# Step 1 of a conv, dense and LoRA kernel: the spread of sample 3's maximum goes from tile 22 to tile 18, VectorE reads it at the end of the step, and the low halves of Y of sample 2 go from GpSimd to VectorE

## The chip, the core and the metric

One core of a Trainium2 chip runs the whole program. Its engines are TensorE (PE, matmuls, with its weight loads as PEld), VectorE (DVE), ScalarE (ACT) and GpSimd (POOL), and SyncE (SP), which issues most of the DMAs. They run side by side, each through its own list of instructions in order, and are held together by semaphores: an instruction may wait until a counter has reached a value, and may raise one when it is done. The metric is the device time of one execution in microseconds (us).

## What is computed

x is 32 samples of 128 channels by 2048 positions, float32. For every sample a grouped convolution (4 groups, 9 taps) is computed with a bias and a term from cond_128; its result goes through a dense layer of 2048 by 2048 and, for some samples, a LoRA product of rank 16 whose adapter depends on the sample; the result is added to x.

```python
def conv(x, c, weight, c_weight, bias):
    out = lax.conv_general_dilated(x, weight, (1,), [(4, 4)], feature_group_count=4)
    return out + einsum('nd,od->no', c, c_weight)[:, :, None] + bias[None, :, None]

def ffn(x, weight, bias, lora_A, lora_B, starts):
    y = einsum('bsd,od->bso', x, weight) + bias
    seg = searchsorted(starts, arange(B), side='right') - 1
    a = clip(seg - 1, 0, 2)
    lo = einsum('bsr,bor->bso', einsum('bsd,brd->bsr', x, lora_A[a]), lora_B[a])
    return y + where((seg > 0)[:, None, None], lo, 0)

out = x + ffn(conv(x, cond_128, ...), ...)
```

## The kernel before

The float32 operands are split: each is scaled by a power of two and written as a high half and a low half in float16, and a product is made of three float16 products (high by high, high by low, low by high). X is the input of the convolution, Y its output and the input of the dense layer. W, the dense weights, stays in on-chip memory in both halves.

Samples 0 and 1 are prepared differently, while the weights arrive. From sample 1 on there is one step per sample n: step 1 is unrolled, steps 2 to 29 are a loop of two steps a turn, 30 and 31 are unrolled again. In step n TensorE makes the dense product of sample n in 32 tiles: tiles 0 to 15 for output chunks 0 and 1, tiles 16 to 31 for chunks 2 and 3. A tile of the second half is three pairs of matmuls (L1011, L1013, L1017). Between tiles, at numbers written out in the code, it runs the four groups of the next sample's convolution, conv(n+1, g) at L991 (in step 1 behind tiles 15, 20, 24 and 27), the transposition of T for the LoRA product (L1053, in step 1 behind tile 25) and the LoRA products (L1071, in step 1 behind tiles 30 and 31). Step n+1 begins by waiting for all four low halves of its Y (yl_ready), for the selected LoRA matrix (asel_ready) and for chunks 0 and 1 of sample n to be read out (evac).

One group g of the next sample passes through four engines. VectorE makes four sums and differences of X (combine_x, L654 to L656); ScalarE their high half (high_x, L438); VectorE their low half (low_x, L660); TensorE convolves (conv); ScalarE brings one half of the result from the accumulators (scale_y, L445), for which the low half of the group before must be done (yl_ready); VectorE puts both together and transposes (conv_out, L676 to L679, transposed in L668); ScalarE makes the high half of Y (high_y, L458). The low half (low_y) is made by VectorE in all later steps (L687), and in step 1 by GpSimd (L374), where VectorE's low_y returns at once. conv(n+1, g) waits for low_x of its group and for the transposition of the group before it.

The scale of X of a sample needs the largest magnitude over all partitions. VectorE makes the maximum of each partition (x_max, L612). In the loop GpSimd then makes the maximum over partitions. For sample 3, in step 1, another way is taken: VectorE writes the 128 maxima on a diagonal (spread, L622), TensorE multiplies it by a matrix of ones (spread_max, L1026, behind tile X3_AT), which puts all maxima in every partition, and VectorE takes the maximum of each row (gather_max, L627). In step 1 VectorE does this read between conv_out(2,0) and stack_t(1) (L757 to L779, which prepares the LoRA operand of sample 1), and computes the scales from it in x_scales (L636 to L643) at the end of the step. The result of the spread lies in the same accumulator bank as the transposed T.

GpSimd also gathers the LoRA rows of each sample with an indirect DMA (gather_b, L404 and L406). For sample 1 it does so ahead of its low halves of sample 2, for sample 2 behind them. SyncE moves inputs and outputs; residual inputs and stores wait for evac, loads of X for c_ready.

Of the kernel before, what the change touches and what calls it, by code (L numbers as in the profile page):

```python
# [35 lines left out]
GROUPS, TAPS, PAD = 4, 9, 4  # L36
# [46 lines left out]
def build(nc, xq_d, xr_d, wt_d, g_d, pack_d, la_d, lb_d, starts_d, bscr_d, table_d, out_d):  # L83
    from contextlib import ExitStack

    with ExitStack() as ctx:
# [6 lines left out]
        def sem(name):  # L93
            return ctx.enter_context(nc.semaphore(name))
# [66 lines left out]
        def xcol(par):  # L161
            return XB + 2 * par
# [52 lines left out]
        tt_done = sem("tt_done")  # L215
# [21 lines left out]
        SPREAD_W = [1, 3, 4, 5]  # L237
        SPREAD_X1 = 2
        SPREAD_X3 = 6
        X3_AT = 22  # L240

        def sums(j):

# [26 lines left out]
        def transposed(n, g):  # L270
            if isinstance(n, int) and n == 0:
                return yt_first[:, :, g * GC:(g + 1) * GC]
            buf = yy_mem[:, 3 * J:4 * J] if isinstance(n, int) and n == 1 and g % 2 == 1 else yt32
            return buf.rearrange("p (k c) -> p k c", c=GC)
# [79 lines left out]
        @block.gpsimd  # L354
        def _(pool):
            nc.gpsimd.memset(zero[:], 0.0)
            nc.gpsimd.memset(ones[:], 1.0)
            nc.gpsimd.memset(t_stack[:], 0.0).then_inc(pool_init, 1)

            done = [0]  # L360

            def all_max(out, src):

                pool.wait_ge(pmax_ready, done[0] + 1)
                nc.gpsimd.partition_all_reduce(out, src, P, RMAX).then_inc(amax_ready, 1)
                done[0] += 1

            def col(k):
                all_max(amax[:, k:k + 1], pmax[:, k:k + 1])

            def low_y(n, par, g):

                pool.wait_ge(yh_ready, 4 * (n - 1) + g + 1)
                nc.gpsimd.tensor_tensor(yt[:, par, 1, :, g * GC:(g + 1) * GC], transposed(n, g),  # L374
                                        yt[:, par, 0, :, g * GC:(g + 1) * GC], ALU.subtract).then_inc(yl_ready, 1)

            col(GX)
            all_max(cmax[:, 1, :], cmax[:, 0, :])
            col(AX_)

            pool.wait_ge(s_braw, 16)
            nc.gpsimd.tensor_copy(b_part[:, 0, :], b_raw).then_inc(pool_chain, 1)
            pool.wait_ge(pool_chain, 1)
            nc.gpsimd.tensor_tensor(b_raw, b_raw, b_part[:, 0, :], ALU.subtract).then_inc(pool_chain, 1)
            pool.wait_ge(pool_chain, 2)
            nc.gpsimd.tensor_copy(b_part[:, 1, :], b_raw).then_inc(pool_chain, 1)
            pool.wait_ge(pool_chain, 3)
            nc.gpsimd.tensor_tensor(b_part[:, 2, :], b_raw, b_part[:, 1, :], ALU.subtract).then_inc(b_parts, 1)
            for g in range(GROUPS):
                low_y(1, 1, g)  # L390
            pool.wait_ge(s_bscr, 16)
            nc.gpsimd.memset(bst[:].bitcast(F32), 0.0).then_inc(bst_zero, 1)
            col(xcol(0))
            def spread_x_max(n, par):
                c = xcol(par)
                pool.wait_ge(pmax_ready, n + X_PMAX)
                nc.gpsimd.tensor_tensor(xmax[:], pmax[:, c:c + 1], zero[:], ALU.add)
                nc.gpsimd.drain()
                nc.gpsimd.partition_all_reduce(amax[:, c:c + 1], xmax[:], P, RMAX).then_inc(amax_ready, 1)

            def gather_b(n):

                pool.wait_ge(out_done, 4 * n)
                nc.gpsimd.tensor_copy(row_n[:], row_i[:, bass.ds(n, 1)])  # L404
                nc.gpsimd.drain()
                pool.indirect_dma_start(bsel[:], None, table_d,  # L406
                                        bass.IndirectOffsetOnAxis(ap=row_n[:], axis=0)).then_inc(s_bsel, 16)

            pool.wait_ge(rows_ready, 1)
            pool.wait_ge(s_table, 16)  # L410
            pool.wait_ge(s_store[1], 16)
            gather_b(1)
            for g in range(GROUPS):
                low_y(2, 0, g)

            def step(n, par, warm=False):
                if warm or n > 1:
                    gather_b(n)
                if warm or 1 < n < N - 2:
                    spread_x_max(n, par)  # L420

            steps(pool, step)
# [165 lines left out]
        def _(dve):  # L588
            count = [0, 0]

            def link(ins):
                ins.then_inc(dve_chain, 1)
                count[1] += 1

            def settle():
                dve.wait_ge(dve_chain, count[0] + count[1])
# [27 lines left out]
            def gather_max(c, k):  # L624

                dve.wait_ge(spread_done, k)
                link(nc.vector.tensor_reduce(amax[:, c:c + 1], spread_ps, AX.X, ALU.max))  # L627
                settle()

            def x_scales(n, par, arrived):  # L630
                c = xcol(par)
                dve.wait_ge(amax_ready, arrived)
                if isinstance(n, int) and n == 1:
                    gather_max(c, SPREAD_X1)

                link(nc.vector.scalar_tensor_tensor(amax[:, c + 1:c + 2], amax[:, c:c + 1], cw[:, 0:1],  # L636
                                                    cmax[:, 1, bass.ds(n, 1)], ALU.mult, ALU.add))
                settle()
                link(scale_of(c, 2))
                settle()  # L640
                link(nc.vector.scalar_tensor_tensor(es[:, par:par + 1], inv[:, c:c + 1], scl[:, c + 1:c + 2],
                                                    inv[:, GX:GX + 1], ALU.mult, ALU.mult))
                nc.vector.tensor_scalar(yb[:, par, :], ctxb[:, :, bass.ds(n, 1)].rearrange("p g n -> p (g n)"),  # L643
                                        scl[:, c + 1:c + 2], None, ALU.mult).then_inc(sc_ready, 1)
# [35 lines left out]
                settle()  # L680
                transpose_y(n, g)

            def low_y(n, par, g, first):
                if first:
                    return
                dve.wait_ge(yh_ready, 4 * (n - 1) + g + 1)
                nc.vector.tensor_tensor(yt[:, par, 1, :, g * GC:(g + 1) * GC], transposed(n, g),  # L687
                                        yt[:, par, 0, :, g * GC:(g + 1) * GC], ALU.subtract).then_inc(yl_ready, 1)
# [207 lines left out]
            def step(n, par, warm=False):  # L896
                nxt = 1 - par
                first = not warm and n == 1
                more = warm or n < N - 1
                ahead = warm or n < N - 2  # L900
                if not first:
                    chunk_out(n - 1, nxt, 2)
                    chunk_out(n - 1, nxt, 3)
                if more:
                    combine_x(n + 1, nxt, 1)

                if more:
                    low_x(n + 1, nxt, 1)
                    if first:
                        x_max(n + 2, par)  # L910
                        spread(xcol(par))
                    conv_out(n + 1, nxt, 0)
                    if first:
                        gather_max(xcol(par), SPREAD_X3)
                        stack_t(n, par)
                    combine_x(n + 1, nxt, 2)
                    low_y(n + 1, nxt, 0, first)
                    if ahead and not first:
                        x_max(n + 2, par)
                    low_x(n + 1, nxt, 2)  # L920
                    conv_out(n + 1, nxt, 1)
                if not first:
                    stack_t(n, par)
                if more:
                    combine_x(n + 1, nxt, 3)
                    low_y(n + 1, nxt, 1, first)
                    low_x(n + 1, nxt, 3)
                    conv_out(n + 1, nxt, 2)
                    low_y(n + 1, nxt, 2, first)
                    select_a(n + 1)  # L930
                if ahead and not first:
                    x_scales(n + 2, par, n + X_PMAX)
                if more:
                    conv_out(n + 1, nxt, 3)
                chunk_out(n, par, 0)
                chunk_out(n, par, 1)
                if more:
                    low_y(n + 1, nxt, 3, first)
                if first:
                    x_scales(n + 2, par, X_PMAX + 1)  # L940
                if ahead:
                    combine_x(n + 2, par, 0)
                    low_x(n + 2, par, 0)
# [16 lines left out]
        def _(pe):  # L960
# [113 lines left out]
            def step(n, par, warm=False):  # L1074
# [10 lines left out]
                for i in range(2 * KT):  # L1085
# [5 lines left out]
                    if more and i in convs:  # L1091
                        conv(n + 1, convs.index(i))
                    if first and i == X3_AT:
                        spread_max(SPREAD_X3)
# [90 lines left out]
```

## Time and profile before

| | |
|---|---|
| median of 3 runs | 1609.91 us (1608.29 to 1610.82) |
| the profiled execution | 1609.26 us |
| its span on the core | 1607.4 us |
| mean granted clock of TensorE | 0.998 of full speed |
| TensorE busy | 1585.7 us, 99% of the span |
| VectorE busy | 1026.5 us, 64% |
| ScalarE busy | 379.3 us, 24% |
| GpSimd busy | 118.7 us, 7% |

The profile is of one execution. The span is the time from the first to the last recorded instruction on the core; the execution's own time is 1.86 us longer. A granted clock of 1.00 is TensorE's higher level, 2.4 GHz, and 0.50 the lower, 1.2 GHz. A step of the loop takes some 48 us; step 1, which the change touches, ends at 156 us of the span.

### The profile page before, as it was taken

To read this page: it belongs to the slowest core of one execution; us is meant where nothing else is said; L and a number is where in the kernel's file an instruction comes from. 1 tells how busy PE (TensorE), PEld (TensorE's weight loads), DVE (VectorE), ACT (ScalarE), POOL (GpSimd) and SP (SyncE) were. 2 spreads that over 40 slices of the span, in tenths; PEclk is the share of its full clock that TensorE was granted. 3 is DMA by queue.
4 is the path that set the end of the run, shared out by engine and by line. 5 is a ranking of instruction groups with operands and counts; after the bars stand their busy time and mean duration, and the time that the engine had idled before them with its cause. 6 is when DMAs were issued, how large, how long until landed. Compare 5 with 4: busy or idle time off the path is not lost.

```text
span 1607.4 us, 23380 instructions
## 1 busy us (share of the span) xinstructions
PE 1585.7 (99%) x8828; PEld 809.9 (50%) x8828; DVE 1026.5 (64%) x2017; ACT 379.3 (24%) x486; POOL 118.7 (7%) x142
## 2 busy tenths in 40 slices
PE   7998999999999999999999999999999999999998
PEld 5544555555555555555555555555555555555554
DVE  7886666657665667565666665666665666666651
ACT  4772221212221212221212221222121222221210
POOL 2102000000000000000000000000000000000000
PEclk9999999999999999999999999999999999999999
DMA  9432122211122211122211222211222211222110
GB/s 399 168 120 80 72 93 92 91 62 56 65 91 91 91 56 59 67 91 91 91 52 56 75 91 91 91 52 52 78 91 91 91 52 53 78 91 91 66 57 35
DMA packets 32965, 139.39 MB, mean 87 GB/s; under 512 B 4144, under 2 KB 6448, under 8 KB 27824
## 3 DMA queue, kind: packets, MB, share of 16 engines
q1 hardware_dynamic: 27904, 121.69, 20.4%
q0 software_dynamic: 4464, 16.25, 3.6%
q10 hardware_dynamic: 576, 1.16, 0.2%
q8 instruction: 13, 0.21, 0.1%
q14 instruction: 8, 0.07, 0.0%
HBM read 103.36 MB, written 35.73 MB: 87 GB/s over the span
## 4 chain that ended last, share of the span: by engine, by line
PE 96%; DVE 2%; ACT 1%; issue 1%; DMA 0%; DVEq 0%; SPq 0%; ACTq 0%
PE out_ps L1011 27%; PE out_ps L1017 27%; PE out_ps L1013 27%; PE conv_ps L991 10%; PE out_ps L1071 2%; PE conv_ps L980 1%; PE out_ps L1044 1%; PE t_ps L1004 0%; ACT wst L508 0%; DMA xq<-in_xq 0%; DVE wst L714 0%; PE t_ps L1006 0%; ACT conv_ps L498 0%; DVE wbound L696 0%; PE t_ps L1107 0%
## 5 line engine op out<-in xcount | busy, mean ns | idle before, releaser
L1011 PE MATMUL out_ps<-wst,yt_mem 128*128 128x512 f16 x1984 | 589.7, 379 | 0.8 <-DVE yy_mem L724 0.8
L1013 PE MATMUL out_ps<-wst,yt_mem 128*128 128x512 f16 x1984 | 590.1, 379 | 0.0
L1017 PE MATMUL out_ps<-wst,yt_mem 128*128 128x512 f16 x1984 | 589.0, 378 | 0.0
L676 DVE SCALAR_TENSOR_TENSOR yy_mem<-yy_mem,yb 128x256 f32<-128x256 f32 x240 | 105.7, 482 | 363.6 <-ACT yy_mem L445 363.6
L1013 PEld LDWEIGHTS out_ps<-wst,yt_mem 128*128 128x128 f16 x1984 | 192.3, 97 | 235.8 <-issue 0.6
L1017 PEld LDWEIGHTS out_ps<-wst,yt_mem 128*128 128x128 f16 x1984 | 158.4, 97 | 175.9 <-issue 0.4
L1011 PEld LDWEIGHTS out_ps<-wst,yt_mem 128*128 128x128 f16 x1984 | 160.7, 97 | 155.0 <-issue 1.2
L660 DVE SCALAR_TENSOR_TENSOR xsp<-yy_mem,scl,xsp 128x1024 f16<-128x1024 f32 x120 | 153.8, 1282 | 97.1 <-ACT xsp L438 97.1
L445 ACT ACTIVATE yy_mem<-conv_ps,es 128x512 f32<-128x512 f32 x120 | 82.4, 687 | 544.8 <-PE conv_ps L991 543.5
L438 ACT ACTIVATE xsp<-yy_mem,scl 128x1024 f16<-128x1024 f32 x120 | 137.8, 1148 | 290.5 <-DVE yy_mem L656 290.5
L991 PE MATMUL conv_ps<-xsp,g_sp 128*128 128x256 f16 x1440 | 177.9, 274 | 6.7 <-DVE yy_mem L668 6.7
L991 PEld LDWEIGHTS conv_ps<-xsp,g_sp 128*128 128x128 f16 x1440 | 136.6, 98 | 42.8 <-issue 7.2
L458 ACT ACTIVATE yt_mem<-yy_mem 128x512 f16<-128x512 f32 x124 | 78.1, 630 | 302.8 <-DVE yy_mem L668 302.8
L724 DVE SCALAR_TENSOR_TENSOR wst<-out_ps,oinv,wst 128x512 f32<-128x512 f32 x124 | 86.0, 735 | 21.0 <-PE out_ps L1071 21.0
L668 DVE STREAM_TRANSPOSE yy_mem<-yy_mem 128x512 f32<-128x512 f32 x124 | 88.1, 711 | 7.5 <-ACT yy_mem L453 3.4
L679 DVE SCALAR_TENSOR_TENSOR yy_mem<-conv_ps,es,yy_mem 128x512 f32<-128x512 f32 x120 | 90.1, 751 | 4.3
L687 DVE TENSOR_TENSOR yt_mem<-yy_mem,yt_mem 128x512 f16<-128x512 f32 x116 | 79.5, 686 | 20.2 <-ACT yt_mem L458 20.2
L1004 PE MATMUL t_ps<-asel,yt_mem 128*128 128x32 f16 x496 | 89.0, 179 | 0.0
L1006 PE MATMUL t_ps<-asel,yt_mem 128*128 128x16 f16 x496 | 85.1, 172 | 0.0
L654 DVE TENSOR_TENSOR yy_mem<-xq 128x512 f32<-128x512 f32 x120 | 81.1, 676 | 0.0
L1004 PEld LDWEIGHTS t_ps<-asel,yt_mem 128*128 128x128 f16 x496 | 48.2, 97 | 58.9
L1006 PEld LDWEIGHTS t_ps<-asel,yt_mem 128*128 128x128 f16 x496 | 47.4, 96 | 59.3
(109 smaller groups left out, 827.2 us busy)
## 6 DMA issues: line engine op xcount, KB each, us to landing
xq<-in_xq SPq DMA_DIRECT2D x32, 1026.5 KB, 6.7
wst<-in_xr SPq DMA_DIRECT2D x62, 512.0 KB, 3.8
out<-wst SPq DMA_DIRECT2D x62, 512.0 KB, 3.0
wst<-in_wt SPq DMA_DIRECT2D x8, 2048.0 KB, 31.4
b_rows_table<-bst SPq DMA_DIRECT2D x1, 1536.0 KB, 6.2
bst<-b_parts_scratch SPq DMA_DIRECT2D x18, 64.0 KB, 2.7
xsp<-in_g SPq DMA_DIRECT2D x1, 768.0 KB, 5.5
b_parts_scratch<-bst SPq DMA_DIRECT2D x1, 588.0 KB, 15.9
```

Of the source, the lines that this page charges most:

```text
L438: nc.scalar.activation(xsp[:, g % 2, 0], comb, ACT.Identity, scale=scl[:, xcol(par):xcol(par) + 1]).then_inc(xh_ready, 1)
L660: nc.vector.scalar_tensor_tensor(xsp[:, g % 2, 1], comb, scl[:, xcol(par):xcol(par) + 1], xsp[:, g % 2, 0], ALU.mult, ALU.subtract).then_i ...
L668: nc.vector.transpose(transposed(n, g), conv_buf(n, g).rearrange("p (k c) -> p k c", c=GC)).then_inc(yt_ready, 1)
L676: link(nc.vector.scalar_tensor_tensor(ys[:, i * PAIRS:(i + 1) * PAIRS], yt32[:, 0:PAIRS], b, yt32[:, PAIRS:J], ALU.add, op))
L679: link(nc.vector.scalar_tensor_tensor(ys, conv_ps[:, 0, :], es[:, par:par + 1], ys, ALU.mult, ALU.add))
L724: nc.vector.scalar_tensor_tensor(both, out_ps[:, c, :], oinv[:, par, c:c + 1], both, ALU.mult, ALU.add).then_inc(evac, 1)
L991: last = nc.tensor.matmul(conv_ps[:, c // 2, (c % 2) * PAIRS:(c % 2 + 1) * PAIRS], g_sp[:, gp, c, g, :], xsp[:, g % 2, xp, c, :], start=(i ...
L1004: return nc.tensor.matmul(t_ps[:, 0:2 * RANK], yh, asel[:, k].rearrange("p s r -> p (s r)"), start=(k == 0), stop=False)
L1006: return nc.tensor.matmul(t_ps[:, 0:RANK], yl, asel[:, k, 0, :], start=False, stop=(k == KT - 1))
L1011: nc.tensor.matmul(out_ps[:, c, :], yh, w_part(c, k, 0), start=(k == 0), stop=False)
L1013: nc.tensor.matmul(out_ps[:, c, :], yh, w_part(c, k, 1), start=False, stop=False)
L1017: nc.tensor.matmul(out_ps[:, c, :], yl, w_part(c, k, 0), start=False, stop=False)
```

## The change

Three things change, all in step 1. TensorE runs the spread of sample 3's maximum behind tile 18 in place of tile 22. VectorE no longer reads its result ahead of stack_t(1) but in x_scales(3), at the end of the step, after a wait for the transposition of T of sample 1 (tt_done). And the four low halves of Y of sample 2 are made by VectorE, at the places in its order where the loop makes them: the first behind combine_x(2,2), the second behind combine_x(2,3), the third behind conv_out(2,2), the fourth behind chunk_out(1,0) and chunk_out(1,1); GpSimd's four are taken out.

```diff
--- before.py
+++ after.py
@@ -237,7 +237,7 @@
         SPREAD_W = [1, 3, 4, 5]
         SPREAD_X1 = 2
         SPREAD_X3 = 6
-        X3_AT = 22
+        X3_AT = 18
 
         def sums(j):
 
@@ -410,8 +410,6 @@
             pool.wait_ge(s_table, 16)
             pool.wait_ge(s_store[1], 16)
             gather_b(1)
-            for g in range(GROUPS):
-                low_y(2, 0, g)
 
             def step(n, par, warm=False):
                 if warm or n > 1:
@@ -632,6 +630,9 @@
                 dve.wait_ge(amax_ready, arrived)
                 if isinstance(n, int) and n == 1:
                     gather_max(c, SPREAD_X1)
+                if isinstance(n, int) and n == 3:
+                    dve.wait_ge(tt_done, 2)
+                    gather_max(c, SPREAD_X3)
 
                 link(nc.vector.scalar_tensor_tensor(amax[:, c + 1:c + 2], amax[:, c:c + 1], cw[:, 0:1],
                                                     cmax[:, 1, bass.ds(n, 1)], ALU.mult, ALU.add))
@@ -680,9 +681,7 @@
                 settle()
                 transpose_y(n, g)
 
-            def low_y(n, par, g, first):
-                if first:
-                    return
+            def low_y(n, par, g):
                 dve.wait_ge(yh_ready, 4 * (n - 1) + g + 1)
                 nc.vector.tensor_tensor(yt[:, par, 1, :, g * GC:(g + 1) * GC], transposed(n, g),
                                         yt[:, par, 0, :, g * GC:(g + 1) * GC], ALU.subtract).then_inc(yl_ready, 1)
@@ -911,10 +910,9 @@
                         spread(xcol(par))
                     conv_out(n + 1, nxt, 0)
                     if first:
-                        gather_max(xcol(par), SPREAD_X3)
                         stack_t(n, par)
                     combine_x(n + 1, nxt, 2)
-                    low_y(n + 1, nxt, 0, first)
+                    low_y(n + 1, nxt, 0)
                     if ahead and not first:
                         x_max(n + 2, par)
                     low_x(n + 1, nxt, 2)
@@ -923,10 +921,10 @@
                     stack_t(n, par)
                 if more:
                     combine_x(n + 1, nxt, 3)
-                    low_y(n + 1, nxt, 1, first)
+                    low_y(n + 1, nxt, 1)
                     low_x(n + 1, nxt, 3)
                     conv_out(n + 1, nxt, 2)
-                    low_y(n + 1, nxt, 2, first)
+                    low_y(n + 1, nxt, 2)
                     select_a(n + 1)
                 if ahead and not first:
                     x_scales(n + 2, par, n + X_PMAX)
@@ -935,7 +933,7 @@
                 chunk_out(n, par, 0)
                 chunk_out(n, par, 1)
                 if more:
-                    low_y(n + 1, nxt, 3, first)
+                    low_y(n + 1, nxt, 3)
                 if first:
                     x_scales(n + 2, par, X_PMAX + 1)
                 if ahead:
```

## Rows read from the trace of the kernel before

**Rows 1.** Page: busy us, share, instructions of each engine; below, one group's row

```profile
PE 1585.7 (99%) x8828; PEld 809.9 (50%) x8828; DVE 1026.5 (64%) x2017; ACT 379.3 (24%) x486; POOL 118.7 (7%) x142
...
L458 ACT ACTIVATE yt_mem<-yy_mem 128x512 f16<-128x512 f32 x124 | 78.1, 630 | 302.8 <-DVE yy_mem L668 302.8
```

**Rows 2.** Waits of TensorE, whole run: us in total, times, longest us

```profile
PE conv_ps L991 <- DVE yy_mem L668: 6.7, 1, 6.7
```

**Rows 3.** Windows: us, busy us per engine, PEclk, DMA share, GB/s

```profile
98.00:100.00 2.00, 1.24 (x7) 0.63 (x8) 2.00 (x3) 1.56 (x3) 0.00 (x0) 1.00 0.28 113
...
140.00:142.00 2.00, 0.35 (x2) 0.28 (x3) 1.96 (x4) 0.46 (x1) 0.00 (x0) 0.50 0.00 0
```

**Rows 4.** Timeline of step 1: start us, us, instruction, [idle before, releaser]

```profile
122.40 0.29 DVE L622 TENSOR_SCALAR diag<-eye,pmax 128x128 f32<-128x128 f32 x1
...
125.24 1.29 POOL L406 DMA_INDIRECT bsel<-b_rows_table,row_n  x1 [0.89 <-issue]
...
131.96 0.39 PE L1026 MATMUL tt_ps<-diag,ones 128*128 128x128 f32 x2
...
132.39 0.29 DVE L627 TENSOR_REDUCE amax<-tt_ps 128x1 f32<-128x128 f32 x1 [7.38 <-PE tt_ps L1026]
...
133.48 0.59 PE L1011 MATMUL out_ps<-wst,yt_mem 128*128 128x512 f16 x2
...
134.36 0.68 DVE L654 TENSOR_TENSOR yy_mem<-xq 128x512 f32<-128x512 f32 x1
...
135.01 1.38 POOL L374 TENSOR_TENSOR yt_mem<-yy_mem,yt_mem 128x512 f16<-128x512 f32 x1 [8.48 <-issue]
...
135.30 1.38 DVE L656 TENSOR_TENSOR yy_mem<-xq 128x256 f32<-128x256 f32 x1
...
137.77 0.67 ACT L445 ACTIVATE yy_mem<-conv_ps,es 128x512 f32<-128x512 f32 x1
...
137.90 1.28 DVE L660 SCALAR_TENSOR_TENSOR xsp<-yy_mem,scl,xsp 128x1024 f16<-128x1024 f32 x1 [1.22 <-ACT xsp L438]
...
139.10 0.87 DVE L676 SCALAR_TENSOR_TENSOR yy_mem<-yy_mem,yb 128x256 f32<-128x256 f32 x2
...
140.79 0.71 DVE L668 STREAM_TRANSPOSE yy_mem<-yy_mem 128x512 f32<-128x512 f32 x1
...
141.65 2.72 PE L991 MATMUL conv_ps<-xsp,g_sp 128*128 128x256 f16 x12 [6.71 <-DVE yy_mem L668]
...
146.19 0.22 PE L1053 MATMUL tt_ps<-eye,t_stack 128*128 128x128 bf16 x1
...
146.24 0.60 PE L1011 MATMUL out_ps<-wst,yt_mem 128*128 128x512 f16 x2
...
148.45 0.31 DVE L734 TENSOR_SCALAR asel<-a_sp,lmask 128x512 f16<-128x512 f16 x1
...
148.83 1.47 PE L991 MATMUL conv_ps<-xsp,g_sp 128*128 128x256 f16 x12
...
149.59 1.52 DVE L740 SCALAR_TENSOR_TENSOR asel<-a_sp,lmask,asel 128x512 f16<-128x512 f16 x1
...
154.03 0.59 PE L1071 MATMUL out_ps<-bsel,tt 128*128 128x512 bf16 x2
...
154.44 1.41 DVE L724 SCALAR_TENSOR_TENSOR wst<-out_ps,oinv,wst 128x512 f32<-128x512 f32 x2 [0.65 <-PE out_ps L1071]
...
156.19 0.60 PE L1011 MATMUL out_ps<-wst,yt_mem 128*128 128x512 f16 x2
```

**Rows 5.** Timeline of VectorE in the loop, 200 to 204 us

```profile
200.58 1.37 DVE L724 SCALAR_TENSOR_TENSOR wst<-out_ps,oinv,wst 128x512 f32<-128x512 f32 x2
201.87 0.68 DVE L687 TENSOR_TENSOR yt_mem<-yy_mem,yt_mem 128x512 f16<-128x512 f32 x1
...
203.40 0.42 DVE L656 TENSOR_TENSOR yy_mem<-xq 128x256 f32<-128x256 f32 x1
```

**Rows 6.** All 31 instructions of line L406, GpSimd's gather: time to landing

```profile
DMA to landing us min/median/max: 5.0/6.5/7.8
```

## The prediction

> **What bounds the kernel now.** I read the busy shares first: TensorE is busy for 99% of the span [rows 1], so time can be won only where TensorE stands still or runs slowly, and work on another engine counts only through such a place. Next the list of who waited for whom, for TensorE alone: the longest wait in the whole run is one of 6.7 us, at the convolution matmuls L991 for VectorE's transposition L668 [rows 2]. The steady loop has no entry in that list; step 1 is the place. The windows around it say the rest: while TensorE stands the granted clock falls to 0.50, the lower of its two levels, 1.2 GHz [rows 3]. So the wait costs twice, once as idle time and once in the matmuls after it.
>
> Last the timeline of step 1, in order of time [rows 4]. VectorE has been idle for 7.38 us, since 125.01, when L627 reads the spread maximum at 132.39, because TensorE runs the spread matmul L1026 only after tile 22, at 131.96. Behind that read stand, in VectorE's fixed order, stack_t, combine_x(2,2), low_x(2,2) and conv_out(2,1), whose transposition ends at 140.79 + 0.71 = 141.50. conv(2,2) starts at 141.65; TensorE would have been there at 134.78 (tile 24 starts at 133.48, a tile takes 1.30: 146.24 to 148.83 is two).
>
> **What TensorE needs without any wait.** From 134.78: conv(2,2), tile 25, the transposition of T, tiles 26 and 27, conv(2,3), tiles 28 to 30, the LoRA product, tile 31, the LoRA product, and step 2 begins. 148.83 to 154.03 is conv(2,3) and three tiles, 5.20, so a convolution takes TensorE 5.20 - 3 x 1.30 = 1.31. The transposition of T takes 0.05 (146.19 to 146.24), and the first LoRA product to the start of step 2 2.16 (154.03 to 156.19). Sum: 134.78 + 1.31 + 1.30 + 0.05 + 2.59 + 5.20 + 2.16 = 147.39. The trace has 156.19, so 8.80 us are lost in this stretch: about 6.87 between 134.78 and 141.65, and 1.93 at the low clock (141.65 to 146.19 is 4.54 for work that takes 2.61).
>
> **Part 1: the spread at tile 18.** It stays one matmul of 0.22 us beside its tile (131.96 to 133.48 less 1.30), moved and not added. Going back from 133.48 over five tiles, conv(2,1) and the spread, tile 18 ends at 133.48 - 6.50 - 1.31 - 0.22 = 125.45. The diagonal that it needs is written at 122.40 + 0.29 = 122.69 [rows 4]: 2.8 us in hand, so TensorE doesn't wait there. Cost nothing; with that cover gone it would be TensorE's idle time.
>
> **Part 2: the read goes into x_scales at the end of the step.** It removes the 7.38 us from VectorE and puts L627's 0.29 behind low_y(2,3). The added wait for tt_done is met long before: T is transposed right after tile 25, some ten us earlier. Queued behind the read are x_scales(3), combine_x(3,0) and low_x(3,0), whose taker is conv(3,0) after tile 7 of step 2; those eight tiles, at 1.30 or more, are 10.4 us, and 0.29 and low_y's 0.68 are what these steps come later by. Cost nothing; without that cover it would be 0.97.
>
> **Part 3: low_y on VectorE.** It adds four instructions of 0.68 each, like those of the loop [rows 5], 2.7 us of VectorE, and removes four of GpSimd (1.38 in the one shown, [rows 4]). GpSimd's gather of sample 1's LoRA rows stays ahead of where these were and is moved past nothing; the next gather, queued behind them before, waits for out_done and is not earlier than that. SP's queue is unchanged. GpSimd's operation also held VectorE up: L656 took 1.38 beside it [rows 4] and 0.42 alone [rows 5].
>
> **The new order, walked through** [rows 4 and 5]. VectorE is free at 125.01. stack_t takes 132.39 to 134.36 less the read, 1.68: 126.69. combine_x(2,2) takes 0.94 to L656 and 0.42 for it, 1.36: 128.05. ScalarE's high half of X follows; before low_x VectorE waits 1.22, and low_y(2,0) (0.68) fits into that: low_x from 129.27 to 130.55. Meanwhile TensorE ends tile 20 at 125.45 + 0.22 + 2.60 = 128.27, conv(2,1) ends at 129.74 (1.47 for the twelve), scale_y(2,1) (0.67) at about 130.45. So conv_out(2,1) runs from 130.55 for 2.40 (139.10 to 141.50) to 132.95, and TensorE can have it 0.15 later (141.50 to 141.65), at 133.10. It comes at 134.78: no wait, 1.7 us in hand.
>
> The next one: combine_x(2,3) to 134.31, low_y(2,1) in the following gap, low_x from 135.53 to 136.81; conv(2,2) ends at 134.78 + 1.47 = 136.25, scale_y(2,2) at 136.97 with a hand-over; conv_out(2,2) to 139.37; TensorE may start at 139.52 and comes at 140.03 (134.78 + 1.31 + 1.30 + 0.05 + 2.59). No wait, but only 0.5 us in hand. This is the tightest place.
>
> Then VectorE waits for the high half (0.63, [rows 1]), does low_y(2,2) to 140.72, and select_a, at most the 2.66 of the trace (148.45 to 149.59 + 1.52), to 143.38. conv(2,3) ends at 141.50, so conv_out(2,3) isn't held: it ends at 145.78 at the latest. L740's 1.52 lies beside a GpSimd operation too, so up to 0.96 of it, by the example of L656, goes away: 144.8 to 145.8.
>
> **What is late next.** Step 2 needs all four low halves. The fourth now stands on VectorE behind the two chunk_out of sample 1, where GpSimd had made it beside them. The LoRA product comes at 147.39 - 2.16 = 145.23, chunk_out starts 0.41 later (154.03 to 154.44), at 145.64, and two chunk_out and a low_y take 1.97 (200.58 to 201.87 + 0.68): 147.61, at TensorE 147.76. That is 0.37 after 147.39, a new short wait; with the late end of select_a 0.5. A pause of such size left the clock alone before: in the window with 0.76 us of idle TensorE the clock is 1.00 [rows 3]. I take 0.37 and no clock; the bounds are 0 (low_y hidden) and 0.5.
>
> **Sum.** Step 2 starts at 147.76 in place of 156.19: 8.43 less. The steps behind it are unchanged and TensorE waits nowhere in them, so nothing gives it back. The profiled execution took 1609.26 (span 1607.4 and 1.86 around it): 1609.26 - 8.43 = 1600.8. The median of the three runs shown is 0.65 above the profiled one, which gives 1601.5 from there; I name 1601.2, between the two.
>
> **A resource that the trace of before doesn't show.** In before VectorE was idle while GpSimd's indirect DMA for sample 1 (issued at 125.24) was prepared; now it works on through that stretch. In the trace the 31 gathers land 5.0 to 7.8 us after issue [rows 6], and 30 of them lie in steps in which VectorE works on (64% of the span, [rows 1]); TensorE needs this one at 145.23, 20.0 us after issue. So I cost it at nothing; the bounds are 0 and the third rival below. The Trainium skill, page "SBUF — State Buffer", section "SBUF: two separate sides", speaks against the change here: GpSimd writes the descriptors of its own DMAs through the port pair that it shares with VectorE, and while VectorE holds the pair the DMA starves; the page has one go from about 620 to about 3100 ns. By that ratio an estimate for this gather is five times 6.5, a landing about 32 us after issue, and TensorE would stand for 12 us. The 30 gathers of the later steps, at 7.8 us or less, don't bear that out.
>
> **Rivals.**
> *First, the forecast:* all convolutions fed in time, a short wait at the start of step 2. 1600.5 (no wait) to 1601.0 against the profiled run. Chance 0.78.
>
> *Second, the wait shrinks and moves to conv(2,3).* The 0.5 us in hand there is small. If combine_x and select_a keep the lengths that they have in before (0.96 more at each combine_x, so that the slowing wasn't GpSimd's), conv(2,3) waits 1.92 - 0.5 = 1.4 us and the entry of step 2 up to 0.8 us more: about 1603. For it: several hand-overs in a row, each assumed at its best. Against it: L656 takes 0.42 wherever no GpSimd operation is beside it. Chance 0.15.
>
> *Third, the other side: the gather starves.* VectorE now has hardly a gap from 125.01 until it waits for the LoRA product at about 145. If GpSimd can prepare its DMA only from then on and needs its own 8.48 us (the idle of L374 behind L406, [rows 4]) and a landing of 6.5, the rows come at 159.9, and TensorE stands for 14.7 us; with the 1.93 for the clock 1609.3 - 8.8 + 16.6 = 1617. It decides from a landing about 27 us after issue (20.0 and 8.8 less the clock's 1.9); short of that the time is between the forecast and no change. Against it: the 30 gathers of the later steps. Chance 0.07, of which 0.03 near no change. This is the case that the Trainium skill's page "SBUF — State Buffer", section "SBUF: two separate sides", speaks for.
>
> That the change doesn't do what it says I leave out: each engine's order is written out by hand, so the read and the low halves are where the code puts them.
>
> **Numbers.** Predicted 1601.2. Range 1599.2 to 1604.5: the low end is 1600.5 less the 1.3 us by which runs of the same kernel differ from their middle (1608.29 to 1610.82), the high end the second rival's 1603 with as much above it. 0.2% (3.2 us) is about what a measurement of this kernel can tell from no change. Faster by more than that 0.93 (the first two), within 0.03, slower 0.04.
>
> **What would show it.** Right: no wait of L991 in TensorE's list, a new one of about 0.4 us at L1011 for VectorE's low_y; the clock at 1.00 from 134 to 148; the spread at about 125.5; low_x(2,2) from about 129.3; step 2's first matmul at about 147.8; four GpSimd subtractions in place of eight. The second rival shows as a wait at L991 near 140. The third shows as a wait of L1071 for the gather. The forecast is wrong if step 2 starts later than about 150, or if TensorE's list has a new wait in the loop.

## The result, and the profile after

The changed kernel takes 1600.76 us (median of 4 runs, 1600.57 to 1601.13); the kernel before took 1609.94 (median of 4, the three shown ahead and one more, 1608.29 to 1610.82). The ratio is 0.9946, 95% interval 0.9934 to 0.9959. The profiled execution took 1601.13 with a span of 1599.3, where before it was 1609.26 and 1607.4.

The list of what TensorE waited for, whole run of the changed kernel, has no convolution L989 (the former L991) waiting for VectorE any more; the 6.7 us of [rows 2] are gone. A new entry stands at the end, for VectorE's low half L686. (Columns: us in total, times, longest us.)

```profile
PE t_ps L962 <- DMA bsel<-in_pack: 6.0, 1, 6.0
PE out_ps L1042 <- DVE yt_mem L669: 1.5, 1, 1.5
PE tt_ps L1024 <- DVE diag L620: 1.1, 1, 1.1
PE out_ps L1009 <- DVE yy_mem L723: 0.8, 1, 0.8
...
PE out_ps L1009 <- DVE yt_mem L686: 0.2, 1, 0.2
```

The windows of step 1 answer to [rows 3] (columns: from:to, the length, then busy us of PE, PEld, DVE, ACT and POOL, PEclk, DMA share, GB/s). TensorE is busy throughout until it lacks 0.18 us between 146 and 148, and the granted clock stays at 1.00, where it had been 0.50 between 140 and 142.

```profile
134.00:136.00 2.00, 2.00 (x15) 1.32 (x14) 1.39 (x4) 1.15 (x1) 0.00 (x0) 1.00 0.00 0
...
140.00:142.00 2.00, 2.00 (x17) 1.46 (x15) 1.57 (x3) 0.71 (x3) 0.00 (x0) 1.00 0.00 0
...
146.00:148.00 2.00, 1.82 (x9) 0.61 (x7) 2.00 (x4) 0.00 (x0) 0.00 (x0) 1.00 0.00 0
```

The timeline of step 1 of the changed kernel answers to [rows 4] (start us, us, instruction, [idle before, releaser]):

```profile
120.56 1.47 PE L989 MATMUL conv_ps<-xsp,g_sp 128*128 128x256 f16 x12
...
125.20 0.19 DVE L756 TENSOR_SCALAR oinv<-inv 128x4 f32<-128x4 f32 x1
...
125.75 0.39 PE L1024 MATMUL tt_ps<-diag,ones 128*128 128x128 f32 x2
...
128.23 0.68 DVE L686 TENSOR_TENSOR yt_mem<-yy_mem,yt_mem 128x512 f16<-128x512 f32 x1
...
132.50 0.71 DVE L669 STREAM_TRANSPOSE yy_mem<-yy_mem 128x512 f32<-128x512 f32 x1
...
135.05 1.47 PE L989 MATMUL conv_ps<-xsp,g_sp 128*128 128x256 f16 x12
...
138.98 0.71 DVE L669 STREAM_TRANSPOSE yy_mem<-yy_mem 128x512 f32<-128x512 f32 x1
...
140.30 1.47 PE L989 MATMUL conv_ps<-xsp,g_sp 128*128 128x256 f16 x12
...
145.91 1.41 DVE L723 SCALAR_TENSOR_TENSOR wst<-out_ps,oinv,wst 128x512 f32<-128x512 f32 x2 [0.67 <-PE out_ps L1069]
147.22 0.59 PE L1069 MATMUL out_ps<-bsel,tt 128*128 128x512 bf16 x2
147.24 0.68 DVE L686 TENSOR_TENSOR yt_mem<-yy_mem,yt_mem 128x512 f16<-128x512 f32 x1
...
148.06 0.60 PE L1009 MATMUL out_ps<-wst,yt_mem 128*128 128x512 f16 x2 [0.24 <-DVE yt_mem L686]
```

stack_t (L756) follows VectorE's transposition without the 7.38 us of idle time; conv(2,2) starts at 135.05 with its transposition done since 133.21, conv(2,3) at 140.30 with 140.30 - (138.98 + 0.71 + 0.15) = 0.46 in hand (0.15 is the hand-over from the transposition to TensorE, 141.50 to 141.65 in [rows 4]); step 2 starts at 148.06. This execution was 0.28 later than that of before already at conv(2,0) (120.56 against 120.28, from the timeline of before), so I measure every kernel below from the start of conv(2,0) to the first dense matmul of step 2. That is 148.06 - 120.56 = 27.50; before it was 156.19 - 120.28 = 35.91. The difference is 8.41 us. From step 2 to the end of the span both take the same, 1607.4 - 156.19 = 1451.2 and 1599.3 - 148.06 = 1451.2: nothing was given back.

### The profile page after: what moved, and what is told of

The parts are those of the page before. It is cut to its first block, busy times and chain, and to the rows that moved or that the text cites. A ratio compares the mean times of both kernels' runs of the same rounds, so it can differ in the third digit from the quotient of the medians.

```text
span 1599.3 us, 23378 instructions
## 1 busy us (share of the span) xinstructions
PE 1584.5 (99%) x8828; PEld 810.0 (51%) x8828; DVE 1027.1 (64%) x2021; ACT 379.4 (24%) x486; POOL 112.9 (7%) x138
## 4 chain that ended last, share of the span: by engine, by line
PE 96%; DVE 2%; ACT 1%; issue 1%; DMA 0%; DVEq 0%; SPq 0%; ACTq 0%
PE out_ps L1009 27%; PE out_ps L1015 27%; PE out_ps L1011 27%; PE conv_ps L989 10%; PE out_ps L1069 2%; PE conv_ps L978 1%; PE out_ps L1042 1%; PE t_ps L1002 0%; ACT wst L506 0%; DVE wst L713 0%; DMA xq<-in_xq 0%; PE t_ps L1004 0%; ACT conv_ps L496 0%; DVE wbound L695 0%; PE t_ps L1105 0%
## 5 line engine op out<-in xcount | busy, mean ns | idle before, releaser
L989 PE MATMUL conv_ps<-xsp,g_sp 128*128 128x256 f16 x1440 | 176.6, 272 | 0.0
L989 PEld LDWEIGHTS conv_ps<-xsp,g_sp 128*128 128x128 f16 x1440 | 136.2, 97 | 35.3
L686 DVE TENSOR_TENSOR yt_mem<-yy_mem,yt_mem 128x512 f16<-128x512 f32 x120 | 82.3, 685 | 20.9 <-ACT yt_mem L456 20.9
```

What stands on the lines that cost most here:

```text
L989: last = nc.tensor.matmul(conv_ps[:, c // 2, (c % 2) * PAIRS:(c % 2 + 1) * PAIRS], g_sp[:, gp, c, g, :], xsp[:, g % 2, xp, c, :], start=(i ...
```

## Experiments

The theory with which I began the experiments, T: conv(2,2) had two late feeds, and each hid the other: the read of the spread, which held VectorE to 132.4, and GpSimd's first low half, which started only at 135.0. Rivals: the read alone made the wait (S), or GpSimd's low halves alone (L). The table sums up all runs; the last column is the stretch just defined, from each run's timeline. The kernel before, run beside each group, had medians of 1609.61 (e1 to e4), 1610.23 (e5 to e8), 1608.90 (e9) and 1609.08 (e10), and each ratio below is to the one beside it; medians of different groups compare no closer than that, the stretch does.

| kernel | median us (range) | conv(2,0) to step 2, us |
|---|---|---|
| before, first four runs | 1609.94 (1608.29 to 1610.82) | 35.91 |
| changed | 1600.76 (1600.57 to 1601.13) | 27.50 |
| e1: late read, GpSimd's low halves | 1606.96 (1606.13 to 1607.70) | 33.67 |
| e2: low halves moved, read as before | 1608.91 (1608.39 to 1609.54) | 34.68 |
| e3: changed, spread at tile 22 | 1601.12 (1600.64 to 1601.35) | 27.50 |
| e4: changed, read ahead of stack_t | 1601.22 (1601.02 to 1601.69) | 27.75 |
| e5: only the first low half moved | 1600.86 (1600.42 to 1601.81) | 27.09 |
| e6: only the first three moved | 1600.21 (1599.84 to 1600.59) | 27.10 |
| e7: changed, LoRA behind tile 29 | 1600.47 (1600.04 to 1600.95) | 27.09 |
| e8: changed, beside e5 to e7 | 1600.89 (1600.66 to 1601.74) | 27.50 |
| e9: e1 with the gather second | 1601.09 (1600.70 to 1601.94) | 27.95 |
| e10: e1 with an early switch | 1602.02 (1601.38 to 1603.12) | 28.69 |

**e1, the spread and the read alone.** Against the changed kernel:

```diff
             gather_b(1)
+            for g in range(GROUPS):
+                low_y(2, 0, g)
...
             def low_y(n, par, g):
+                if isinstance(n, int) and n == 2 and g in range(GROUPS):
+                    return
```

> Parts 1 and 2 of the change alone: spread behind tile 18, read in x_scales; GpSimd keeps the four low halves of sample 2. Theory T (two late feeds, one hiding the other): GpSimd's first low half still starts 8.48 us behind its gather, at about 135.0, and ends at 136.4; ScalarE's L445 for group 1 waits for it, conv_out(2,1) takes 2.40 from 137.1, so conv(2,2) starts at about 139.7 in place of 134.8: a wait of about 4.9 us, the clock falls again, and of the 8.4 us only about 2.0 are won: 1607.3 to 1608 us. Rival S (the late read alone made the wait): no wait at L991, about 1600.5 us.

The time is 1606.96, ratio 0.9983 (0.9974 to 0.9993), and conv(2,2) waits 4.64 us. The timeline of e1:

```profile
134.97 1.14 POOL L374 TENSOR_TENSOR yt_mem<-yy_mem,yt_mem 128x512 f16<-128x512 f32 x1 [8.53 <-issue]
...
136.20 0.69 ACT L445 ACTIVATE yy_mem<-conv_ps,es 128x512 f32<-128x512 f32 x1 [7.07 <-POOL yt_mem L374]
136.93 0.88 DVE L679 SCALAR_TENSOR_TENSOR yy_mem<-yy_mem,yb 128x256 f32<-128x256 f32 x2 [6.48 <-ACT yy_mem L445]
...
139.49 2.72 PE L993 MATMUL conv_ps<-xsp,g_sp 128*128 128x256 f16 x12 [4.64 <-DVE yy_mem L671]
```

The rows are one chain: GpSimd's low half, ScalarE, VectorE, TensorE. With the read gone, GpSimd's late start is what TensorE waits for. S is out: the read alone wins 35.91 - 33.67 = 2.24 of the 8.41.

**e2, the low halves alone.** Against the changed kernel:

```diff
-        X3_AT = 18
+        X3_AT = 22
...
-                if isinstance(n, int) and n == 3:
-                    dve.wait_ge(tt_done, 2)
-                    gather_max(c, SPREAD_X3)
...
                     if first:
+                        gather_max(xcol(par), SPREAD_X3)
                         stack_t(n, par)
```

> Part 3 alone: VectorE makes the four low halves of sample 2; spread behind tile 22 and read ahead of stack_t(1) as before. Theory T: VectorE still stands until 132.4 for the spread; what goes is the 0.96 us by which GpSimd held L656 up, and behind the wait the fourth low half costs 0.4 at the start of step 2. The wait of L991 is 5.8 to 6.0 us, 0.5 us won in all: 1609.3 us, no change that can be told. Rival L (GpSimd's late low halves alone made the wait): about 1600.8 us.

```profile
141.53 2.72 PE L987 MATMUL conv_ps<-xsp,g_sp 128*128 128x256 f16 x12 [5.75 <-DVE yy_mem L666]
```

The time is 1608.91, ratio 0.9997 (0.9987 to 1.0006), no change that the times tell. The wait is 5.75, just below the 5.8 to 6.0 expected, but the stretch is shorter by 35.91 - 34.68 = 1.23, not 0.5; the rest is the clock, which came back sooner (last section). L is out. The parts alone win 2.24 and 1.23, together 8.41: what each takes away lies mostly under the other.

**e3, the spread back behind tile 22.** The changed kernel with X3_AT = 22.

> The whole change but for the spread, which stays behind tile 22; the read is in x_scales at the end. Theory T: VectorE no longer waits for the spread in mid-step, so its place is of no account; the same as the changed kernel, 1600.8 us. Rival P (the earlier tile is what helps): the read or something behind it is late, 1602 us or more.

1601.12, ratio 0.9948 (0.9932 to 0.9965), and 27.50 us in the stretch, to the hundredth that of the changed kernel. With the read at the end, the tile of the spread is of no account.

**e4, the read back ahead of stack_t.** Spread behind tile 18.

```diff
-                if isinstance(n, int) and n == 3:
-                    dve.wait_ge(tt_done, 2)
-                    gather_max(c, SPREAD_X3)
...
                     if first:
+                        gather_max(xcol(par), SPREAD_X3)
                         stack_t(n, par)
```

> The whole change but for the read, which stays ahead of stack_t(1); the spread is behind tile 18. Theory T: VectorE waits about 0.9 us for the spread and takes 0.3 for the read, so its chain runs 1.2 us later; conv(2,2) has 1.7 us in hand and doesn't wait, conv(2,3) has 0.5 (0.8 with VectorE's own pause there) and waits about 0.4: 1601.2 us. Rival P2 (nothing in this stretch is that tight): no wait at L991, 1600.8 us. Rival Q (the order on VectorE decides, not the tile): most of the gain is lost, 1605 us or more.

The timeline of e4:

```profile
126.48 0.29 DVE L625 TENSOR_REDUCE amax<-tt_ps 128x1 f32<-128x128 f32 x1 [0.90 <-PE tt_ps L1022]
...
137.97 0.22 PE L1049 MATMUL tt_ps<-eye,t_stack 128*128 128x128 bf16 x1
...
140.00 0.71 DVE L666 STREAM_TRANSPOSE yy_mem<-yy_mem 128x512 f32<-128x512 f32 x1
...
140.86 1.47 PE L987 MATMUL conv_ps<-xsp,g_sp 128*128 128x256 f16 x12
```

VectorE waits 0.90 and reads; conv(2,2) is in time, and conv(2,3) starts at 140.86, 0.15 after the transposition, where TensorE would have been at 137.97 + 0.05 + 2.59 = 140.61. So it waits 0.25 us (0.4 expected) and the stretch is 27.75, 0.25 longer than that of the changed kernel. conv(2,3) is the tight place, and it is tight by about what the prediction says. With the low halves moved, the earlier tile alone serves nearly as well as the late read alone (e3): either takes most of the wait off VectorE.

**e5 to e8: which low halves, and the wait at step 2.** e5 leaves groups 1 to 3 on GpSimd, e6 group 3 only, and VectorE leaves these out; e7 runs the first LoRA product behind tile 29; e8 is the changed kernel beside them.

```diff
             gather_b(1)
+            for g in (1, 2, 3):        (e6: (3,))
+                low_y(2, 0, g)
...
-([15, 20, 24, 27], 25, 30) if first
+([15, 20, 24, 27], 25, 29) if first    (e7)
```

> The changed kernel with only the first low half (group 0) on VectorE; GpSimd keeps groups 1 to 3. Theory T: of the four moves only this one takes work off the path, because GpSimd's first one is held 8.5 us behind its gather; the second is needed only at about 136.3 and GpSimd can start it at 135.0. No wait at L991 near 134.8, at most 0.3 us near 140, and none at the start of step 2, where GpSimd makes the fourth beside chunk_out. From the start of conv(2,0) to the start of step 2 27.1 to 27.4 us (27.50 in the changed kernel, 35.91 before): 1600.4 us. Rival V (all four have to go, since GpSimd's slow subtractions hold VectorE up each time): 1602 us or more, with a wait of 1 us or more at L991.

> The changed kernel with the fourth low half back on GpSimd. Theory T: the wait of 0.41 at the start of step 2 is this one instruction standing behind two chunk_out on VectorE; beside them on GpSimd it is done before they are, and the wait goes: conv(2,0) to step 2 27.1 us, 1600.35 us. Rival W (the wait is for chunk_out itself, or GpSimd's subtraction slows chunk_out): 27.5 us or more, 1600.8 us.

> The changed kernel with the first LoRA product of step 1 behind tile 29 in place of 30. Theory T: chunk_out may start 1.3 us earlier, at the end of conv_out(2,3), so the fourth low half is done by about 147.3 and the wait of 0.41 at the start of step 2 goes: conv(2,0) to step 2 27.1 us, 1600.35 us. Rival W: the gathered rows or T aren't there a tile earlier and the LoRA product waits: 1601 us or more.

> The changed kernel itself, on the same chip as the three others: 1600.8 us, 27.50 us from conv(2,0) to step 2, for a comparison of 0.4 us that different chips or hours would blur.

All three have 27.09 or 27.10 us in the stretch and no entry of the low half in TensorE's list; e8 has 27.50 again. The timeline of e7, the last LoRA product and step 2 behind it without a pause:

```profile
146.17 0.68 DVE L686 TENSOR_TENSOR yt_mem<-yy_mem,yt_mem 128x512 f16<-128x512 f32 x1
...
146.94 0.59 PE L1069 MATMUL out_ps<-bsel,tt 128*128 128x512 bf16 x2
147.37 0.60 PE L1009 MATMUL out_ps<-wst,yt_mem 128*128 128x512 f16 x2
```

So the new wait is 27.50 - 27.09 = 0.41, it is the fourth low half behind the two chunk_out, and it goes if that half is made beside them (e6) or if they start earlier (e7). V is out: moving the first low half alone brings the whole gain. The medians follow for e6 and e7 (0.68 and 0.42 under e8's 1600.89), not for e5 (0.03 under it); four tenths of a us is too little for these times to settle, the stretch in one trace of each does. Of all kernels run, e6 has the lowest median, ratio to before 0.9940 (0.9926 to 0.9953); the intervals of e5, e7 and e8 overlap it.

**e9, GpSimd's first low half ahead of its gather.** I held the pause of 8.5 us in front of GpSimd's first subtraction for something that follows the gather. Against e1:

```diff
+            low_y(2, 0, 0)
             gather_b(1)
-            for g in range(GROUPS):
+            for g in range(1, GROUPS):
                 low_y(2, 0, g)
```

> As the first of these runs (spread behind tile 18, read in x_scales, GpSimd keeps all four low halves), but GpSimd makes the first low half ahead of its gather and the other three behind it. Theory T (GpSimd's pause of 8.5 us belongs to the change from the gather to a subtraction): the first low half is done at about 127, conv(2,2) doesn't wait; the pause now falls between the gather (about 128 to 129.3) and the second low half, which starts at about 137.8 and ends at 139.0; conv(2,3) waits about 2.3 us; GpSimd makes the fourth beside chunk_out, so step 2 starts without a wait, 29.4 us after conv(2,0): 1602.7 us. Rival G (GpSimd's first subtraction after a long pause starts late whatever stands ahead of it): conv(2,2) still waits 4.6 us, 1607 us.

Neither forecast came: conv(2,2) doesn't wait, conv(2,3) waits 0.70, and the time is 1601.09. The timeline of GpSimd in e9:

```profile
126.45 1.16 POOL L374 TENSOR_TENSOR yt_mem<-yy_mem,yt_mem 128x512 f16<-128x512 f32 x1 [21.15 <-ACT yt_mem L459]
127.55 0.19 POOL L404 COPY row_n<-row_i 128x1 int32<-128x1 int32 x1
128.63 1.34 POOL L406 DMA_INDIRECT bsel<-b_rows_table,row_n  x1 [0.88 <-issue]
135.06 1.17 POOL L374 TENSOR_TENSOR yt_mem<-yy_mem,yt_mem 128x512 f16<-128x512 f32 x1 [5.09 <-ACT yt_mem L459]
```

The second low half starts behind the gather as soon as ScalarE has its input (134.34 + 0.63 = 134.97), with no pause of its own. T's reading of the pause falls; its two late feeds stay. What changed place is a pair of GpSimd's queue records that belong to L374. In e9 and in the kernel before:

```profile
L374 POOLq MODIFY_POOL_CONFIG  x2: 82/82/83, 105.2 to 105.3; - x2
```

```profile
L374 POOLq MODIFY_POOL_CONFIG  x2: 37/37/37, 126.6 to 126.7; - x2
```

In e9 they stand at 105, right behind GpSimd's maximum over partitions; in the kernel before at 126.6, when L374's turn came behind the gather. A pause of 8.5 us from 105.3 on would end at about 113.8, in GpSimd's idle time, so e9 cannot show it. The new theory, C: GpSimd changes its configuration at the first tensor_tensor behind a maximum over partitions, in program order.

**e10, the switch made early.** Against e1 (one addition that nothing uses):

```diff
             col(xcol(0))
+            nc.gpsimd.tensor_tensor(xmax[:], zero[:], zero[:], ALU.add)
```

> As the first of these runs (spread behind tile 18, read in x_scales, GpSimd keeps all four low halves behind its gather), with one GpSimd addition of 128x1 zeros into a scratch column put in right behind its maximum over partitions at 103.4 us. Theory C (the pause of 8.5 us is a change of GpSimd's configuration at the first tensor_tensor behind a maximum over partitions, shown by the MODIFY_POOL_CONFIG records, and not a price of the gather): the change now falls into GpSimd's idle time from 104.7 on; the first low half starts right behind the gather, at about 126.6; conv(2,2) doesn't wait, conv(2,3) waits 0.5 to 1 us because GpSimd still holds up single VectorE operations; 1601 us. Theory T as held before the last run (the pause belongs to a subtraction behind a gather): the first low half starts at 135.0, conv(2,2) waits 4.6 us, 1607 us.

```profile
103.75 1.30 POOL L365 PARTITION_ALL_REDUCE amax<-pmax  x1 [39.70 <-DVE pmax L613]
112.08 0.27 POOL L394 TENSOR_TENSOR xmax<-zero 128x1 f32<-128x1 f32 x1 [7.03 <-issue]
...
125.59 1.29 POOL L407 DMA_INDIRECT bsel<-b_rows_table,row_n  x1 [0.89 <-issue]
126.92 1.17 POOL L374 TENSOR_TENSOR yt_mem<-yy_mem,yt_mem 128x512 f16<-128x512 f32 x1
```

```profile
L394 POOLq MODIFY_POOL_CONFIG  x2: 83/83/83, 105.0 to 105.0; - x2
```

C holds: the pause, 7.03 here, stands in front of the addition (L394), the records now belong to it and L374 has none, and the first low half follows the gather at 126.92. conv(2,2) doesn't wait; 1602.02, 4.94 less than e1 in the medians and 33.67 - 28.69 = 4.98 in the stretch. conv(2,3) waits 1.44, more than the 0.5 to 1 expected, because GpSimd holds VectorE up twice, by more than I had thought:

```profile
126.23 1.90 DVE L773 TENSOR_TENSOR t_f<-t_f,t_stack 128x16 f32<-128x16 f32 x1
...
135.62 1.38 DVE L660 TENSOR_TENSOR yy_mem<-xq 128x256 f32<-128x256 f32 x1
```

The same instruction took 0.17 in the changed kernel (L768 there); here it ends at 128.13, with GpSimd's subtraction (126.92 + 1.17 = 128.09). L660 took 0.42 earlier in the same run (at 129.55), with nothing of GpSimd beside it.

## Why the prediction was right, and where it was not

*The place and the size of the loss.* 8.80 us against TensorE's own path, of which 6.87 idle and 1.93 at the low clock: the kernels without a late feed (e5, e6, e7) take 27.09 to 27.10 in the stretch, 35.91 - 27.09 = 8.82. Right. (The prediction's 5.20 - 3 x 1.30 is 1.30 and not 1.31; with the tile at 2.59 / 2 it is 1.31. The high end of its range, 1603 and as much above, would be 1604.3. Neither matters.)

*The cause of the wait.* Here the prediction told half. It named one late feed, the read of the spread. That GpSimd's first low half, which stood at 135.01 in [rows 4], would by itself have kept conv(2,2) waiting isn't in it; the low halves come in only as work added to VectorE and as what had held L656 up. By its account the read was the loss, and e1 shows the read alone to be worth 2.24 of the 8.41. The forecast came out because the change took both feeds away and the walk through the new order was made with both gone; that it did not have to tell one from the other is luck.

*The walk through the new order.* It gave conv(2,2) 1.7 us in hand: measured 135.05 - (132.50 + 0.71 + 0.15) = 1.69. It gave conv(2,3) 0.5: measured 0.46, and e4 shows that 1.2 us more on VectorE's chain (0.90 of wait and the read) opens a wait there. The second rival's place was the right one: conv(2,3) waits 0.70 in e9 and 1.44 in e10, where GpSimd makes the low halves. Its condition, that the slowing wasn't GpSimd's, didn't come: the instruction that is L656 in the kernel before takes 0.42 in the changed kernel and in e2, where the low halves are moved, and 1.38 beside a GpSimd subtraction in e9 (at 135.13) and e10 (135.62).

*What is late next.* 0.37 us at the start of step 2, behind two chunk_out and a low half: measured 0.41 (148.06 less 147.22 + 0.43). TensorE's list shows only 0.2 of it, because it counts from the modelled end of the matmul before. The clock stayed at 1.00, as taken.

*The sum.* 8.43 forecast, 8.41 measured in the stretch. The profiled run is 1601.13 and not 1600.8 because it was 0.28 late before step 1 began to differ. Between the profiled run and the median I had named a value 0.4 above what was measured, 1601.2 against 1600.76. The medians differ by 9.18, which is 0.77 more than the stretch; runs of the kernel before lie up to 2.5 us apart, so that the median came so close to the named value is luck in part.

*The gather.* Costed at nothing: it landed 5.1 us after issue in the changed kernel, 5.0 before. The third rival didn't come. Neither did what the Trainium skill's page "SBUF — State Buffer", section "SBUF: two separate sides", would make of it, that a DMA issued by GpSimd starves while VectorE holds the port pair that the two share; whether any of VectorE's instructions beside this gather held it, no run shows.

```profile
DMA to landing us min/median/max: 5.1/5.1/5.1
```

*What failed.* The step that read the 8.48 us in front of L374 as GpSimd's own work for its gather, and on which the third rival's 1617 rested ("needs its own 8.48 us"). e9 and e10 show a change of GpSimd's configuration, which has nothing to do with the gather but for standing behind it in the queue. The forecast didn't hang on it, as both readings go away with the low halves. But the wider reading, that GpSimd's low halves had to be moved to VectorE to come in time, doesn't hold: with the read moved, an addition of 128x1 zeros gives 35.91 - 28.69 = 7.22 of the 8.41, and the first low half ahead of the gather 35.91 - 27.95 = 7.96.

## What to carry to other kernels

Where a wait has two late feeds, taking one away can win little (2.24 and 1.23 here) and both together nearly all (8.41 of 8.82), so walk each feed of the waiting instruction back to its own last releaser before judging a part by itself. Before moving work off an engine whose instruction starts late, ask what it does in the pause in front: here a one-off switch could have been paid in idle time. And cost what is moved at the end of the step as well: four instructions that fit everywhere else cost 0.41 us where one stands behind the last read-out.

## What the runs showed of the hardware that I had not expected

GpSimd pauses when it goes from a maximum over partitions to tensor_tensor: 8.48 us in [rows 4], 8.53 in e1, 8.31 in e5, 7.03 in e10, with MODIFY_POOL_CONFIG records at its start; a copy and the indirect DMA in between don't trigger it. The way back shows in the loop: each of its 28 maxima over partitions (L399 in the kernel before) follows a tensor_tensor, has such records, and starts after a pause, 172.9 us in all or 6.2 each. The Trainium skill, page "GPSIMD Engine Reference", section "2.1 Instruction dispatch", counts about 6 us, with no instruction to be seen in the profile, for the first call of freshly loaded code on GpSimd. The pauses here, 6.2 us on average in the loop and 7.03 to 8.53 in step 1, are near it or somewhat longer; what GpSimd does in them no run shows.

GpSimd's instructions also hold back small operations of VectorE, its indirect DMA among them: the copies of 128x16 in stack_t take 0.17 us, but in the changed kernel three take 0.42, 0.34 and 0.28, and all end between 126.78 and 126.80, where the gather's instruction (125.51 + 1.29 = 126.80) ends. Three copies earlier beside the same instruction take 0.17 each, so it is only in its last part that the gather holds them. In e1, e3 and e5 to e8 the same three are as long; in e2, e4 and the kernel before, where stack_t runs after the gather's instruction, none takes more than 0.18. So it is VectorE that waits for the gather here, by some 0.1 us in all, and not the gather for VectorE.

```profile
126.36 0.42 DVE L770 CAST t_stack<-t_f 128x16 bf16<-128x16 f32 x1
126.45 0.34 DVE L771 CAST t_stack<-t_f 128x16 bf16<-128x16 f32 x1
126.52 0.28 DVE L776 CAST t_stack<-scl 128x3 bf16<-128x3 f32 x1
```

And the low clock's price does not simply grow with the wait. conv(2,2) and tile 25 take 2.61 us at the high clock; after a wait of 4.64 they took 1.53 more (e1), after 5.75 1.26 more (e2), after 6.71 1.93 more (before), each in one profiled execution. Between 144 and 146 the granted clock was 0.59 before and 0.96 in e2, though the matmuls had begun again at 141.65 and 141.53: in e2 it rose sooner. Why was not settled.
